# An attention and mixture kernel: VectorE turns the first keys, key quantisation spread over other units, the residual sum in halves, loads in another order

## The edit

Set 0 of the keys is turned by VectorE, between its two pairs of query rotations, and no longer by GpSimd. The steps of sets 1 to 3 stand between other units: maximum and minimum a unit later, both rounding steps of sets 2 and 3 in one unit (5 and 9), ScalarE's scaling behind the exponentials of units 3 and 7 and its back-scaling one unit later than before. VectorE takes the maximum of `w2` in unit 12 and the two rounding steps of `w1`, `w3` in units 13 and 14 (before: 14, 12, 13). GpSimd adds the residual in two halves, ahead of the second root, and not in one piece behind it. The second half of `x` is loaded from ScalarE's queue; three small loads move from ScalarE's queue to the end of the first loads of SyncE's, and two others go ahead of the bias.

```diff
--- before.py
+++ after.py
@@ -276,7 +276,6 @@
         def _(sp):
             tiles_of_x = x.rearrange("b (i p) d -> p (b i) d", p=P)
             sp.dma_start(x_sb[:, 0:T // 2, :], tiles_of_x[:, 0:T // 2, :]).then_inc(s_x, 16)
-            sp.dma_start(x_sb[:, T // 2:T, :], tiles_of_x[:, T // 2:T, :]).then_inc(ev("second_half_of_x"), 16)
             sp.dma_start(wkv_sb[:], Wkv).then_inc(s_wkv, 16)
             sp.dma_start(wq_full[:], Wq).then_inc(s_wqf, 16)
             for h in range(2):
@@ -293,6 +292,10 @@
                     (wg[:], w_gate)]):
                 sp.dma_start(dst, src).then_inc(ev("b_in"), 16)
             sp.dma_start(wo_sb[:], Wo.rearrange("(c p) d -> p c d", p=P)).then_inc(s_wo, 16)
+            for dst, src in ((vn_c[0:DH, :], cond[1].rearrange("(d o) -> d o", o=1)),
+                             (vn_c[DH:P, :], cond[1].rearrange("(d o) -> d o", o=1)),
+                             (gout_b[:], g_out.partition_broadcast(P))):
+                sp.dma_start(dst, src).then_inc(ev("late_small_in"), 16)
             sp.wait_ge(ev("w_chain"), W_PLACE[0, 3] + 1)
             half = P // 2
             sp.dma_start(sq_swap[0:half, :], q_stat[half:P, 2, 0:HB]).then_inc(ev("scales_swapped"), 16)
@@ -460,8 +463,7 @@
             rope_sum(0, 0)
             pool.wait_ge(ev("kv_ints"), 1)
             rope_sum(0, 1)
-            key_products(0, 0)
-            key_sum(0, 0)
+            pool.wait_ge(ev("k_ready"), 1)
             rope_sum(1, 0)
             rope_sum(1, 1)
             for n in range(UNITS_B):
@@ -482,9 +484,16 @@
             scale2(0)
 
 
+            def residual(half):
+
+                hs = slice(half * 4, half * 4 + 4)
+                pool.wait_ge(ev("rms2_y"), half + 1)
+                pool.tensor_tensor(hx[:, hs, :], y_sb[:, hs, :], x_sb[:, hs, :], ALU.add).then_inc(ev("hx_ready"), 1)
+
             split("hn_ready", 0, "hn_split")
+            residual(0)
+            residual(1)
             root_of_squares("rms2", 1)
-            pool.tensor_tensor(hx, y_sb[:], x_sb[:], ALU.add).then_inc(ev("hx_ready"), 1)
             scale2(1)
             scale13(1)
             split("hn_ready", 1, "hn_split")
@@ -494,17 +503,15 @@
 
         @block.scalar
         def _(act):
+            act.dma_start(x_sb[:, T // 2:T, :], x.rearrange("b (i p) d -> p (b i) d", p=P)[:, T // 2:T, :]).then_inc(ev("second_half_of_x"), 16)
             act.dma_start(gin_c[:], g_in.rearrange("(d o) -> d o", o=1)).then_inc(ev("gain_in"), 16)
             act.dma_start(nk_b[:], cond[0].partition_broadcast(P)).then_inc(ev("null_key_in"), 16)
+            for dst, src in ((nb_b[:], null_bias.partition_broadcast(P)),
+                             (vn_b[:], cond[1].partition_broadcast(P))):
+                act.dma_start(dst, src).then_inc(s_small, 16)
             for i in (1, 0):
                 act.dma_start(bias_sb[i][:], bias[0:2, i * P:(i + 1) * P, 0:(i + 1) * P].rearrange("h q k -> q h k")).then_inc(
                     s_bias1 if i else s_bias0, 16)
-            for dst, src in ((nb_b[:], null_bias.partition_broadcast(P)),
-                             (vn_b[:], cond[1].partition_broadcast(P)),
-                             (vn_c[0:DH, :], cond[1].rearrange("(d o) -> d o", o=1)),
-                             (vn_c[DH:P, :], cond[1].rearrange("(d o) -> d o", o=1)),
-                             (gout_b[:], g_out.partition_broadcast(P))):
-                act.dma_start(dst, src).then_inc(s_small, 16)
             act.wait_ge(s_ident, 1)
             act.activation(warm[:], identf[:, 0:1], ACT.Exp)
             act.wait_ge(ev("gain_in"), 16)
@@ -593,6 +600,7 @@
             act.wait_ge(s_pe0, 10)
             act.activation(keys, ps[:, 2:4, :].rearrange("p b c -> p (b c)"), ACT.Copy, scale=float(DH) ** -0.5).then_inc(s_act0, 1)
             q_copy(0, 1)
+            act.wait_ge(ev("late_small_in"), 48)
             pair(0)
             for hp in range(1, PAIRS_A - 1):
                 pair(hp)
@@ -704,12 +712,12 @@
                     turned_copy_b(n - 3)
                 if n >= 4:
                     mix_copy_b(n - 4)
-                if n in (3, 7):
-                    scale_kv(n // 7, 1)
                 if n:
                     exps_b(n - 1)
-                if n in (1, 5, 9):
-                    dequantise_kv(*{1: (1, 0), 5: (0, 1), 9: (1, 1)}[n])
+                if n in (4, 8):
+                    scale_kv(n // 8, 1)
+                if n in (2, 6, 10):
+                    dequantise_kv(*{2: (1, 0), 6: (0, 1), 10: (1, 1)}[n])
                 if n in (3, 7, 11):
                     copy_keys(*{3: (1, 0), 7: (0, 1), 11: (1, 1)}[n])
             last = UNITS_B - 1
@@ -840,7 +848,7 @@
 
             dve.wait_ge(s_pe0, 11)
 
-            dve.wait_ge(s_small, 16 * 5)
+            dve.wait_ge(s_small, 16 * 2)
             m0(dve.scalar_tensor_tensor(out=snull[:], in0=ps[:, 6, 0:T * HA].rearrange("p (t h) -> p t h", h=HA),
                                         scalar=-float(DH) ** -0.5, in1=nb_b[:].unsqueeze(1).to_broadcast([P, T, HA]),
                                         op0=ALU.mult, op1=ALU.subtract))
@@ -1025,6 +1033,7 @@
                     src = output_psum(t)
                     ins = dve.tensor_scalar(xh[:, t, :], src, mv[:, t, 0:1], rstd[:, t:t + 1], ALU.subtract, ALU.mult)
                 link(ins)
+                dve.wait_ge(ev("late_small_in"), 48)
                 dve.tensor_tensor(y_sb[:, hs, :], xh[:, hs, :], gout_b[:].unsqueeze(1).to_broadcast([P, 4, D]),
                                   ALU.mult).then_inc(ev("rms1_y"), 1)
 
@@ -1146,9 +1155,28 @@
             rope_q(0, 1, 1)
             kv_low(0, 0, link)
             kv_ints(0, 0, link)
-            for hd in range(2):
-                for k in range(2):
-                    rope_q(1, hd, k)
+            rope_q(1, 0, 0)
+            rope_q(1, 0, 1)
+
+            def turn_first_keys():
+
+                dve.wait_ge(ev("k_dequantised"), 1)
+                h = D // 2
+                kq = kv_sb[:, 0:4, 0, :].rearrange("p (b i) c -> p b i c", i=2)
+                kr = k_rot[:, 0:4, 0, :].rearrange("p (b i) c -> p b i c", i=2)
+                r = rot_k.rearrange("p (b i) c -> p b i c", i=2)
+                cos = cs_tok[:, :, 0, :].unsqueeze(1).to_broadcast([P, 2, 2, D])
+                dve.tensor_tensor(kr, kq, cos, ALU.mult)
+                for a, b in ((0, h), (h, 0)):
+                    sin = cs_tok[:, :, 1, a:a + h].unsqueeze(1).to_broadcast([P, 2, 2, h])
+                    ins = dve.tensor_tensor(r[:, :, :, a:a + h], kq[:, :, :, b:b + h], sin, ALU.mult)
+                ins.then_inc(ev("keys_rotated"), 1)
+                dve.wait_ge(ev("keys_rotated"), 1)
+                dve.tensor_tensor(kr, kr, r, ALU.add).then_inc(ev("k_ready"), 1)
+
+            turn_first_keys()
+            rope_q(1, 1, 0)
+            rope_q(1, 1, 1)
             kv_max(1, 0, link)
             kv_min(1, 0, link)
 
@@ -1159,8 +1187,8 @@
                 dve.tensor_tensor(y, ps[:, bank, :].rearrange("p (t d) -> p t d", d=D), y, ALU.add).then_inc(ev("rms2_y"), 1)
 
 
-            between = {0: [(kv_low, 1, 0), (kv_ints, 1, 0)], 1: [(kv_max, 0, 1)], 2: [(kv_min, 0, 1)], 3: [(kv_low, 0, 1)], 4: [(kv_ints, 0, 1)],
-                       5: [(kv_max, 1, 1)], 6: [(kv_min, 1, 1)], 7: [(kv_low, 1, 1)], 8: [(kv_ints, 1, 1)]}
+            between = {0: [(kv_low, 1, 0)], 1: [(kv_ints, 1, 0)], 2: [(kv_max, 0, 1)], 3: [(kv_min, 0, 1)], 5: [(kv_low, 0, 1), (kv_ints, 0, 1)],
+                       6: [(kv_max, 1, 1)], 7: [(kv_min, 1, 1)], 9: [(kv_low, 1, 1), (kv_ints, 1, 1)]}
             for n in range(UNITS_B):
                 if n >= 3:
                     turned_copy_b(n - 3)
@@ -1180,11 +1208,11 @@
                     min13(0)
                     levels_c(0, slice(0, 2 * FG))
                 if n == 12:
+                    max2(0)
+                if n == 13:
                     low13(0)
-                if n == 13:
+                if n == 14:
                     ints13(0)
-                if n == 14:
-                    max2(0)
                 if n == 15:
                     min2(0)
                     levels_c(0, slice(2 * FG, 3 * FG))
@@ -1245,7 +1273,7 @@
 
                 first = q * 2 + half
                 if q == 0 and e == 0:
-                    dve.wait_ge(ev("hx_ready"), 1)
+                    dve.wait_ge(ev("hx_ready"), 2)
                 if e:
                     dve.wait_ge(ev("added_0"), first + 1)
                 elif q:
```

## The program it belongs to

```python
# 4 sequences x 256 tokens x 128 features
y = layernorm_attention(x)          # 16 heads of 64, one shared key and value head, bias, null key
xn = rms(y, g1)
q = xn @ qgroup(w_q).T              # 8 heads of 128
k = xn @ qgroup(w_k).T              # 2 key heads
v = xn @ qgroup(w_v).T
k = qgroup(k)                       # 4-bit levels for each token and head: max, min, scale, round
q = q * cos + rot_half(q) * sin
k = k * cos + rot_half(k) * sin     # "turning" the keys
v = qgroup(v)
attn = softmax(causal(q @ k.T / sqrt(128)))
h = y + (attn @ v) @ qgroup(w_o).T
hn = rms(h, g2)
moe = sum over 8 experts of rw[e] * (silu(hn @ qgroup(w1[e]).T) * (hn @ qgroup(w3[e]).T)) @ qgroup(w2[e]).T
out = x + h + moe
```

## The kernel as it stood

| what | value |
|---|---|
| median of three runs | 415.72 us |
| profiled execution, its own time | 415.52 us |
| its span in the profile | 413.8 us |
| granted TensorE clock, mean | 0.984 |
| busy: TensorE matmul, VectorE, ScalarE, GpSimd | 86%, 75%, 58%, 38% |
| chain that ended last: TensorE, VectorE, GpSimd, issue, ScalarE | 44%, 21%, 14%, 11%, 7% |
| the four scalings of `normalise_rms` on VectorE at 156 us, with GpSimd idle for all but the first 0.1 us | 0.87 us |
| load of `w2` of the first experts: issue at 240.47 us, to landing | 3.1 us |

### One profiled run, no edit

The page is one execution under the profiler, slowest core; times in us unless marked ns, Lnnn a source line. Parts: engine busy times, 40 slices in busy tenths (PEclk is TensorE's granted clock), DMA queues, the critical chain, the costliest instruction groups (busy, mean ns, idle before and its releaser), DMA issues.

```text
span 413.8 us, 7595 instructions
## 1 busy us (share of the span) xinstructions
PE 354.8 (86%) x2626; PEld 282.5 (68%) x2626; DVE 308.7 (75%) x824; ACT 238.8 (58%) x744; POOL 159.1 (38%) x139
## 2 busy tenths in 40 slices
PE   1979898989999887577989887979799899999996
PEld 0556565656668865356767776859687687888885
DVE  3598999976762469685776775678889989895654
ACT  1369797979984436456756633556456346446331
POOL 5035464546553143568573783250620220300000
PEclk9999999999999999898989998999999999999999
DMA  6601011011100110000000012003102100000000
GB/s 205 184 28 39 14 33 34 15 40 27 40 14 2 57 33 1 2 0 0 2 0 1 2 44 77 13 19 118 44 11 80 44 2 2 0 2 3 0 26 27
DMA packets 19577, 13.28 MB, mean 32 GB/s; under 512 B 2250, under 2 KB 18644, under 8 KB 19540
## 3 DMA queue, kind: packets, MB, share of 16 engines
q1 hardware_dynamic: 14308, 9.52, 7.7%
q10 hardware_dynamic: 5232, 3.29, 2.8%
HBM read 12.27 MB, written 0.52 MB: 31 GB/s over the span
## 4 chain that ended last, share of the span: by engine, by line
PE 44%; DVE 21%; POOL 14%; issue 11%; ACT 7%; DMA 1%; DVEq 0%; SPq 0%; ACTq 0%; POOLq 0%
PE ps L1698 4%; DVE px L869 4%; PE ps L1690 4%; POOL qrT L404 3%; PE ps L1353 3%; PE ps L1371 3%; PE ps L1665 3%; POOL px L409 3%; PE ps L1555 3%; PE ps L1669 3%; PE ps L1335 2%; PE ps L1666 2%; PE ps L1670 2%; POOL px L378 2%; PE ps L1317 2%
## 5 line engine op out<-in xcount | busy, mean ns | idle before, releaser
L378 POOL TENSOR_TENSOR px<-px,rec 128x1024 f32<-128x1024 f32 (+1 forms) x32 | 47.0, 1470 | 63.8 <-DVE rec L882 63.8
L762 ACT ACTIVATE oT<-ps,weight_stat 128x512 f32<-128x512 f32 x56 | 38.3, 686 | 49.4 <-PE ps L1666 49.2
L520 ACT ACTIVATE px<-px,negm 128x129 f32<-128x129 f32 (+1 forms) x128 | 56.6, 448 | 10.0 <-DVE negm L877 10.0
L1240 DVE SCALAR_TENSOR_TENSOR oT<-ps,weight_stat,oT 128x512 f32<-128x512 f32 x56 | 41.7, 748 | 20.8 <-ACT oT L762 17.2
L869 DVE CUSTOM_DVE_ANT_0 px<-ps,bias 128x128 f32<-128x128 f32 (+1 forms) x128 | 37.9, 351 | 4.4 <-PE ps L1335 3.7
L409 POOL TENSOR_TENSOR px<-px,rec 128x1024 f32<-128x1024 f32 (+1 forms) x16 | 25.2, 1576 | 36.7 <-DVE rec L1069 36.6
L1371 PE MATMUL ps<-pt,v_sb 128*64 128x128 f32 x384 | 28.0, 280 | 8.7 <-DVE pt L890 5.8
L1371 PEld LDWEIGHTS ps<-pt,v_sb 128*64 128x64 f32 x384 | 20.6, 136 | 20.4 <-DVE pt L890 11.5
L1549 PE MATMUL ps<-pt,kv_sb 128*128 128x256 f32 x96 | 28.4, 440 | 5.3 <-DVE pt L1077 3.2
L890 DVE COPY pt<-ps 128x512 f32<-128x512 f32 x32 | 21.8, 680 | 14.6 <-PE ps L1353 14.6
L1353 PE MATMUL ps<-identf,px 128*128 128x128 f32 x192 | 27.5, 279 | 5.1 <-POOL px L378 5.1
(11 more groups left out here) (238 smaller groups left out, 936.1 us busy)
## 6 DMA issues: line engine op xcount, KB each, us to landing
wraw<-in_L_ffn_w SPq DMA_DIRECT2D x12, 192.0 KB, 2.6
bias<-in_fside_16xSxS ACTq DMA_DIRECT2D x8, 256.0 KB, 2.7
bias<-in_fside_16xSxS ACTq DMA_DIRECT2D x8, 128.0 KB, 2.2
k_rot<-in_L_ffn_w SPq DMA_DIRECT2D x2, 448.0 KB, 3.2
kv_sb<-in_L_ffn_w SPq DMA_DIRECT2D x2, 448.0 KB, 3.5
kv_sb<-in_L_ffn_w SPq DMA_DIRECT2D x4, 192.0 KB, 3.1
x_sb<-in_x SPq DMA_DIRECT2D x2, 256.0 KB, 4.6
wq_full<-in_L_cond_Wq SPq DMA_DIRECT2D x1, 512.0 KB, 7.0
```

The costliest lines, as they stand in the source:

```text
L378: pool.tensor_tensor(px[u][:, :, 0:W], px[u][:, :, 0:W], rec[u][:].unsqueeze(2).to_broadcast([P, 4, W]), ALU.mult).then_inc(s_norm, 1)
L520: ins = act.activation(px[u][:, k, 0:W + 1], px[u][:, k, 0:W + 1], ACT.Exp, bias=negm[u][:, k:k + 1], scale=-1.0, accum_out=sums[u][:, k:k ...
L762: act.activation(gate[n % NBUF], ps[:, 2 * (n % 2), :], ACT.Silu, scale=st[n // (2 * FG) % 2][:, 2, s:s + 1]).then_inc(ev("gate_ready"), 1)
L1240: dve.scalar_tensor_tensor(out=up[n % NBUF], in0=ps[:, 2 * (n % 2) + 1, :], scalar=st[n // (2 * FG) % 2][:, 2, FG + s:FG + s + 1], in1=gat ...
```

## Timing with the edit

Change in run time: -3.5%.

The changed kernel has a median of 401.77 us in four runs (400.5 to 403.44) against 416.39 us before: ratio 0.9653, 95% interval 0.9595 to 0.971.

The account below looks back on a forecast made before the run. It took no single engine to bound the second attention, but a chain across four in-order engines. Terms 1 + 5 + 1.5 + 1.5 + 0.5 = 9.5 us, taken as 8 us, gave 407.7 us, between 403.0 and 412.5.

Parts of the forecast that it names:

- no engine had over 20 us of work in a four-unit period of 24 us: Second attention: units wait on a chain across four in-order engines, each with 20 us of work or less per 24 us.
- Key steps off the path: Second attention, key sets 1 to 3: new order takes steps off the path to exponentials and TensorE's queries, 5 us gained.
- The maxima that the forecast had ready at 185.3 us: Unit 3: ScalarE's scaling, 2.45 us, stands ahead of exponentials whose maxima were ready at about 185.3 us.
- the 2 us for each set that I had counted: Key sets 1 to 3, new order: 2 us for the first sets, 2 us for the second, 1 us for the third.
- First keys turned by VectorE: Ahead of the units: keys come 2 us sooner, set 1's maximum slips behind two rotations, 1 us gained.
- Rounding of w1 and w3: Unit 12: maximum of w2 fills VectorE's 2.09 us stand for GpSimd's scaling of w1 and w3, 1.5 us gained.
- Second half of x: Load at the start: the second x half ended its load on the chain; earlier issue gives about 0.5 us.
- Residual in halves: Four scalings, 2.90 us beside GpSimd's residual, 0.87 us without: in halves the sum is over before, 1.5 us gained.
- a next limit: Whole sum: some of the 9.5 us will be lost to the next limit, so 8 us taken.
- The forecast loss: VectorE, with 2 us more work, becomes the limit; keys arrive late, giving 419 us; chance 0.03 for slower by over 1%.

## Review

### Why the prediction was right in direction and wrong in size

**What made the kernel faster.** The main cause is that steps which waited for another engine no longer stand ahead of work that TensorE waits for: its waits went, and with them some of the stretches at a lower clock behind them. Two edits do this. The new units for the steps of key sets 1 to 3 took the kernel alone from 416.4 to 409.1 us (with an interval of about 3 to 9 us), and putting the old units back into the changed kernel cost 3.9 us. The rounding of `w1` and `w3` one unit later gave 4.1 us alone (412.4 us). Which of the two is worth more, the runs do not settle. Then come the second half of `x` on ScalarE's queue (413.75 us alone, 2.7 us) and the halved residual (2.03 us between the traces: 2.90 us for four scalings before, 0.87 us after; it was not run alone). The parts add up to more than 14.6 us, since the first two both save the same fall of TensorE's clock: units 12 to 13 took 8.75 us before, 7.07 us with the key steps moved alone and 5.77 us with the rounding moved alone.

**The failed step: the forecast priced waits alone and put the clock behind them at nothing.** In the kernel before, TensorE stood 1.9 us in units 3 and 7 and 2.4 us in unit 12, and behind each wait the granted clock was 0.54 to 0.63 for about 4 us, that is, for most of the stretch at 1.2 GHz and not at 2.4. With idle transposes put into these waits, and no wait shortened, the kernel took 412.6 us and not 416.0, so these falls of the clock cost 3.4 us, about a quarter of what the whole change gained. With TensorE's waits filled in both kernels 11.0 us are left between them (412.6 and 401.6 us). The forecast also said that no engine had over 20 us of work in a four-unit period of 24 us; TensorE had 21.3 us in it, slow stretch included, which was a sign of the clock. The Trainium skill, TensorE: Matmul & The Clock Gate, section "HAM oscillation — how this bites in real kernels", describes a kernel in which TensorE waits for each load and every piece of work behind such a wait starts on the halved clock. The traces agree in kind, with eight value products in 3.4 and 3.5 us behind the waits and in 1.9 us elsewhere. But the waits here are shorter than those of the page's kernel, and the fall did not follow every time: the same 1.59 us wait was followed by a clock of 0.57 in the profiled execution of the changed kernel and of 1.0 in that of the kernel with the key steps moved alone.

**Key steps off the path: predicted 5 us, measured 7.3 us alone and 3.9 us by taking them out of the whole.** The mechanism was right in part: ScalarE's scaling and VectorE's minimum stood ahead of exponentials and rotations in units 2 and 3 and held TensorE. (The maxima that the forecast had ready at 185.3 us were ready at 184.7 us, which changes nothing in the sum.) Four units took 24.0 us before and 21.95 us with the steps moved, at the 2 us for each set that I had counted. That this number came out is luck, since 1.36 us of the 2.0 us are the clock: with the old order and the clock held up, the same four units took 22.6 us. The schedule itself gives some 0.7 us for each period. 1.2 us more came ahead of unit 0, and 1.7 us at unit 12, which I had not counted for this part.

**First keys turned by VectorE: predicted 1 us, alone 1.0 us by medians, with an interval that holds zero (0.9962 to 1.0014).** The keys are ready 4.6 us sooner on the clock of the profile, 2.6 us of which is the earlier start; the 2 us left are what the forecast counted for the keys. With this edit alone, unit 0 came 1.2 us sooner behind the first root, and unit 1 then came 6.33 us behind unit 0, not 4.83, in a stretch where the granted clock fell to 0.50 behind the same waits that the kernel before passed at 1.0. So the schedule's own share, about 1 us as forecast, is not told apart from the clock. From the first root to unit 0 the turn gave 1.2 us alone, the key steps 1.2 us alone, and both together 2.7 us. Both together were forecast at 6 us; from the first root to unit 10 they gave 6.8 us in the execution of the changed kernel whose clock stayed up, 2.7 us of it clock, and 3.3 us in the one with two falls in the units.

**Rounding of w1 and w3: predicted 1.5 us, measured 4.1 us.** This is the term most mis-sized, by 2.6 us. I counted VectorE's 2.09 us stand for GpSimd, less some loss. Behind it TensorE stood 2.43 us for a copy, then did eight value products in 3.54 us and not 1.97. With this edit alone, both are gone: units 11 to 13 take 9.1 us, not 13.2. About 1.6 us of it is the clock; the rest is the wait itself, which was longer for TensorE than the 2.09 us of VectorE.

**Second half of x: predicted 0.5 us, measured 2.7 us alone.** I took the DMA row as an end that an earlier issue would hardly move. Its statistics started at 5.1 us, not 7.0, and in the trace of the load moved alone all 1.9 us of this were still there at the first root behind the first attention (139.35 us, not 141.26). The other 0.8 us of the median lie inside the interval, which goes from 1.7 to 3.6 us.

**Residual in halves: predicted 1.5 us, measured 2.0 us between two traces.** The four scalings take 0.87 us when GpSimd's sum is over before them. The Trainium skill, SBUF — State Buffer, section "Who interferes with whom", says that VectorE and GpSimd share a pair of ports, held by one of them at a time. By that rule scalings that use the pair wait for a sum that took it first, and the trace agrees: the sum ran from 292.32 to 294.68 us, and the scalings, started at 292.45 us, took 2.90 and not 0.87 us. Whether the halves are needed was not tried: the second half's sum started at 278.50 us, and a sum in one piece, 2.36 us long, would by these numbers also have been over before the root at 280.98 us, so the new place may be all that counts.

**The sum itself.** I added 9.5 us and took 8, for a next limit that would eat some. None did: apart from the clock that the key steps and the rounding both save at unit 12, each part lay in a stretch of its own, and the span after the last of them was 118.4 us in both traces. The misses are 2.6 us for the rounding, about 2 us for the load, 1.5 us for this allowance and 0.5 us for the residual; together they are about what lies between 8 and 14.6 us. The forecast loss, with VectorE as the new limit, did not come: the four units with two roundings in one of them took 21.95 us with the key steps moved alone.

**Open.** Why the clock falls behind a wait in one execution and not in the next, and where the executions at a mean clock of 0.987 lose it. Filling the changed kernel's two waits for keys left its median at 401.6 us. Its profile shows the clock below full at 20 to 30 us and 161 to 171 us too, but those falls cost nothing that shows: the first root came at 138.65 us with them and at 139.11 us in the execution at a clock of 1.0, and unit 0 came 36.75 us behind it in both.

### What to carry to other kernels

Price a wait of TensorE together with the instructions behind it: look at the granted clock of the stretch behind it, and compare the same matmuls elsewhere. When a shape takes nearly twice its usual time just behind a wait, removing the wait can give back that time too, here 1.6 us on top of a wait of 2.4 us. In a chain of in-order engines, put a step that must wait behind the work that others wait for, one unit later if need be; and read more than one execution, since a single profile hid 3 us of this change.

### What the runs showed of the hardware

- Behind waits of 1.6 to 2.4 us the granted TensorE clock was at times 0.5 to 0.6 for about 4 us and at times 1.0. Waits of 1.45, 1.03 and 0.84 us close together were followed by a clock of 0.50 in one trace and 1.0 in another. Work that nobody needs, put into waits of 1.9 and 2.4 us, kept the clock at 1.0 behind them and made the kernel 3.4 us faster.
- Executions of one kernel differ by it: the changed one took 400.5 us at a mean clock of 1.0 and 403.4 us at 0.981.
- Four scalings of 128x128 on VectorE took 0.87 us alone and 2.90 us beside a GpSimd sum of 2.36 us; one GpSimd normalisation took 3.58 us, not 1.9, beside a rounding on VectorE that had started 0.15 us ahead of it and took its usual 1.99 us; where the normalisation started first, 0.08 us ahead, the rounding took 2.85 us and not 2.00.
- Two halves of one load, issued 0.5 us apart on one queue, let their statistics start at 4.33 and 7.02 us; issued on two queues, at 4.02 and 5.09 us, the second without a wait.
